# Half of a message loop's target rows by one-hot products in bf16 parts instead of indirect gathers

**Profile.** How to read it: one execution, slowest core, us unless ns; L and a number is a source line. 1 busy time by engine, 2 the same in 40 slices (tenths; PEclk the granted TensorE clock), 3 DMA queues, 4 the chain that set the end, 5 groups by cost and what they waited for, 6 DMA issues and landing times. The chain is left out here.

```text
span 10112.4 us, 165839 instructions
## 1 busy us (share of the span) xinstructions
PE 7731.4 (76%) x40546; PEld 6274.7 (62%) x40547; DVE 5069.1 (50%) x11567; ACT 2645.2 (26%) x4965; POOL 6837.6 (68%) x6771
## 2 busy tenths in 40 slices
PE   1688886777677776777777777999999936478887
PEld 0344445666566665666666665888888825367774
DVE  8532003444344443444344444888888848444442
ACT  3344441111111111111111112555555527211110
POOL 0466666777677776777777776777777755677770
PEclk5788886777777777777777777999999969688888
DMA  8444544222322224222222224888888835222224
GB/s 252 159 171 163 175 171 73 51 51 51 70 56 52 50 52 75 50 52 52 49 66 51 51 52 107 238 237 242 242 241 239 238 66 162 71 62 63 63 62 145
DMA packets 795928, 1155.20 MB, mean 114 GB/s; under 512 B 317271, under 2 KB 484955, under 8 KB 788035
## 3 DMA queue, kind: packets, MB, share of 16 engines
q1 hardware_dynamic: 314351, 633.76, 20.3%
q0 software_dynamic: 226304, 312.67, 13.8%
q10 hardware_dynamic: 255058, 206.29, 7.7%
HBM read 870.95 MB, written 281.10 MB: 114 GB/s over the span
## 5 line engine op out<-in xcount | busy, mean ns | idle before, releaser
L1174 POOL DMA_INDIRECT gx_l<-xr,gi_l x4160 | 4043.1, 972 | 1469.1 <-issue 875.8
L1863 PE MATMUL psum<-cw,xa 128*128 128x256 f32 x6656 | 1530.3, 386 | 20.1 <-DVE xa L1949 15.5
L1296 DVE TENSOR_TENSOR pre_s_l<-psum,gx_l 128x512 f32<-128x512 f32 x520 | 359.8, 692 | 2201.5 <-DMA gx_l<-xr,gi_l 2193.8
L1863 PEld LDWEIGHTS psum<-cw,xa 128*128 128x128 f32 x6656 | 1256.3, 193 | 234.1 <-issue 70.9
L1339 PE MATMUL psum<-ptab,oht 128*128 x6656 | 1161.3, 348 | 281.4 <-issue 218.2
L1339 PEld LDWEIGHTS psum<-ptab,oht 128*128 128x128 f32 x6656 | 1102.7, 259 | 373.1 <-issue 372.0
L852 POOL DMA_INDIRECT ein<-edge_rows,edge_at x832 | 805.6, 968 | 730.8 <-DMA edge_rows<-rows_e 305.6
L1283 DVE TENSOR_TENSOR xT<-xT,psum 64x128 f32 x3328 | 926.8, 278 | 649.6 <-DVE xT L1283 582.0
L1071 POOL DMA_INDIRECT counts<-pair_n,pair_at x832 | 898.0, 1079 | 353.1 <-issue 233.0
L1850 POOL DMA_INDIRECT gx<-xr,gi x832 | 888.2, 1068 | 351.4 <-issue 253.5
L1920 ACT COPY xT<-psum 32x512 f32<-32x512 f32 x1664 | 957.6, 575 | 367.1 <-PE psum L1888 349.2
(11 more groups left out here) (371 smaller groups left out, 9648.8 us busy)
## 6 DMA issues: line engine op xcount, KB each, us to landing
slots<-eo SPq DMA_DIRECT2D x208, 568.0 KB, 2.9
wkv<-slots ACTq DMA_DIRECT2D x208, 568.0 KB
kr<-keyrow_s SPq DMA_DIRECT2D x416, 256.0 KB
shb<-shT SPq DMA_DIRECT2D x1664, 64.0 KB
gx_l<-xr,gi_l POOLq DMA_INDIRECT x4160, 2.4
vtab<-kv ACTq DMA_DIRECT2D x208, 256.0 KB
v_in<-vtab SPq DMA_DIRECT2D x104, 512.0 KB, 3.5
counts<-zeros SPq DMA_DIRECT2D x25, 1600.0 KB, 6.9
```

What stands on the lines that cost most here:

```text
L1174: pool.indirect_dma_start(gx[j][:, c_, :], None, xr, bass.IndirectOffsetOnAxis(ap=gi[j][:, c_:c_ + 1], axis=0)).then_inc(rows_in[j][h].sem ...
L1863: ins = pe.matmul(bank[2 + p][:, t % 2 * OKV:(t % 2 + 1) * OKV], xa[j][:, c, t * P:(t + 1) * P], cw[:, c, :], start=c == 0, stop=c == KC - 1)
```

**Starting point.**

- median of 3 executions: 10096.73 us (10065.07 to 10106.77)
- profiled execution: 10114.18 us, span 10112.4 us
- PE busy: 7731.4 us (76%)
- weight loads (PEld): 6274.7 us (62%)
- DVE busy: 5069.1 us (50%)
- ACT busy: 2645.2 us (26%)
- POOL busy: 6837.6 us (68%)

**Computes.**

```python
def _L0_gnn_ref(h, edges, W_in, b_in, eW1, eb1, eW2, eb2, nW1, nb1, nW2, nb2, W_out, b_out):
    row, col = (edges[0], edges[1])          # source and target of each edge
    h = h @ W_in + b_in                      # N x 128
    def layer(hc, p):
        w1, b1, w2, b2, m1, c1, m2, c2 = p
        m = jnp.concatenate([hc[row], hc[col]], axis=1)
        m = jax.nn.silu(m @ w1 + b1)         # E x 64
        m = jax.nn.silu(m @ w2 + b2)
        agg = jax.ops.segment_sum(m, row, num_segments=N)
        z = jnp.concatenate([hc, agg], axis=1)
        z = jax.nn.silu(z @ m1 + c1)
        return (hc + (z @ m2 + c2), None)
    h, _ = jax.lax.scan(layer, h, (eW1, eb1, eW2, eb2, nW1, nb1, nW2, nb2))
    return h @ W_out + b_out
```

**Patch.** The entries by which the edges are sorted change: by block of sources, then by target. The tiles are then put in a new order, so that the last four of each turn's eight span at most two blocks of targets. For these four tiles the target row is no longer gathered: the table of target products is kept on the chip (`sq`), split once a layer into three bf16 parts that add up to it (`qs3`), and each tile takes its rows by one-hot products over two neighbouring blocks, all three parts in one product of 192 columns; VectorE adds the three parts with a reduction. The four other tiles are gathered as before. The keys of a turn are read with 1,536 instead of 1,024 columns.

```diff
+NEAR = 4
+SPAN = 2
-            step(dve.tensor_scalar(ai[:, 0:EC], src[:], NODES, ABOVE, ALU.logical_shift_left, ALU.bitwise_or))
+            step(dve.tensor_scalar(ibuf[:], ibuf[:], 7, ABOVE, ALU.logical_shift_left, ALU.bitwise_or))
+            step(dve.tensor_scalar(ai[:, 0:EC], src[:], 7, BLOCKS, ALU.logical_shift_right, ALU.logical_shift_left))
+            step(dve.tensor_tensor(ai[:, 0:EC], ai[:, 0:EC], ibuf[:], ALU.bitwise_or))
+            step(dve.tensor_scalar(ibuf[:], src[:], P - 1, None, ALU.bitwise_and))
...
+        def slots_dve(rows_):
+
+            at = {x: t_[:] for x, t_ in of_tile.items()}
+            step(dve.tensor_scalar(pads_in[:], rows_[:].bitcast(I32), 7, 2 ** NODES - 1, ALU.logical_shift_right, ALU.bitwise_and))
+            windows_dve()
...
+            step(dve.tensor_scalar(at["wide"], at["last"], float(SPAN * P), None, ALU.is_ge))
...
+            slots_set.at(dve.scalar_tensor_tensor(slot_i[:], four_i[:], float(NEAR), at["rank"], ALU.mult, ALU.add))
+            return counted
...
+        def place_rows_pool(rows_):
+            pool.wait_ge(slots_set.sem, slots_set.n)
+            pool.nop(nofuse=True)
+            for c in range(W):
+                rows_placed.at(pool.indirect_dma_start(
+                    placed_rows, bass.IndirectOffsetOnAxis(ap=slot_i[0:TURNS, c:c + 1], axis=0),
+                    rows_[0:TURNS, c * P:(c + 1) * P], None), 16)
+
+        def rows_back_sp():
+            sp.wait_ge(rows_placed.sem, rows_placed.n)
+            sp.nop(nofuse=True)
+            rows_back.at(sp.dma_start(rows_p[0:TURNS, :], placed_rows.rearrange("(q c) e -> q (c e)", c=W)), 16)
+            rows_back.at(sp.dma_start(firsts[:], placed_rows[:, 0:1].rearrange("t a -> a t"), allow_slow_non_contiguous=True), 16)
...
@@ edge_messages @@
+            near = NEAR if o == "s" else 0
+            fetched, keys_w = W - near, (W + near) * P
+            lookback = fetched // PAIR - 2
...
-                        for c_ in range(W):
+                        for c_ in range(fetched):
                             h = c_ // PAIR
                             if c_ % PAIR == 0 and (h >= 2 or k.has(0, 1)):
-                                s_, two_back = (0, rows_in[j][h - 2]) if h >= 2 else (1, rows_in[k.buf(1, AHEAD)][h + 2])
+                                s_, two_back = (0, rows_in[j][h - 2]) if h >= 2 else (1, rows_in[k.buf(1, AHEAD)][h + lookback])
...
+                    if near and k.fixed and k.t == 2:
+                        parts_dve()
...
-                        dve.tensor_scalar(oht[:], kr[j][:], lane[:, 0:1], None, ALU.is_equal).then_inc(oht_set.sem, 1)
+                        if near:
+                            for u, of in enumerate((lane, lane_next)):
+                                dve.tensor_scalar(near_oht[:, u, :], kr[j][:, W * P:keys_w], of[:, 0:1], None, ALU.is_equal)
+                        dve.tensor_scalar(oht[:], kr[j][:, 0:W * P], lane[:, 0:1], None, ALU.is_equal).then_inc(oht_set.sem, 1)
...
                         dve.wait_ge(local_done.sem, local_done.n + i + 1)
-                        for h in range(W // PAIR):
-                            dve.wait_ge(rows_in[r][h].sem, rows_in[r][h].n + k.uses(3, AHEAD) * (16 * PAIR))
                         if k.has(3, 2):
                             dve.wait_ge(pre_turned.sem, pre_turned.n + i - 1)
-                        dve.tensor_tensor(pre_s[j][:], bank[0][:, :], gx[r][:, :, :].rearrange("p t f -> p (t f)"), ALU.add).then_inc(pre_done.sem, 1)
+                        if near:
+                            for x in range(2):
+                                dve.tensor_reduce(pre_s[j][:, (2 + x) * P:(3 + x) * P].rearrange("p (t f) -> p t f", f=D),
+                                                  near_ps(x).rearrange("p (t s f) -> p t f s", t=2, s=3), AX.X, ALU.add)
+                        for h in range(fetched // PAIR):
+                            dve.wait_ge(rows_in[r][h].sem, rows_in[r][h].n + k.uses(3, AHEAD) * (16 * PAIR))
+                        if near:
+                            for x in range(2):
+                                ins = dve.tensor_tensor(pre_s[j][:, x * P:(x + 1) * P], fetched_ps(x),
+                                                        gx[r][:, 2 * x:2 * x + 2, :].rearrange("p t f -> p (t f)"), ALU.add)
+                        else:
+                            ins = dve.tensor_tensor(pre_s[j][:], bank[0][:, :], gx[r][:, :, :].rearrange("p t f -> p (t f)"), ALU.add)
+                        ins.then_inc(pre_done.sem, 1)
...
+        def parts_dve():
+
+            hi, mid, low = (qs3[:, :, x, :] for x in range(3))
+            step(dve.tensor_copy(hi, sq[:]))
+            step(dve.tensor_tensor(sq[:], sq[:], hi, ALU.subtract))
+            step(dve.tensor_copy(mid, sq[:]))
+            step(dve.tensor_tensor(low, sq[:], mid, ALU.subtract))
+
         def gather_p(i):
-            bl = blocks_of(pe, "s", i)
-            for t in range(W):
-                ins = pe.matmul(bank[0][:, t * D:(t + 1) * D], oht[:, t * P:(t + 1) * P],
-                                ptab[:, bass.ds(bl[t // PER["s"]] * D, D)], start=True, stop=True)
+
+            bl, win = blocks_of(pe, "s", i), windows_of(i)
+            for x in range(2):
+                for t in (2 * x, 2 * x + 1):
+                    at = x * 4 * 512 + 2 * 3 * D + t % 2 * D
+                    pe.matmul(PS[:, at:at + D], oht[:, t * P:(t + 1) * P], ptab[:, bass.ds(bl[t] * D, D)],
+                              start=t % 2 == 0, stop=True, skip_group_check=True)
+                for t in (2 * x, 2 * x + 1):
+                    at = x * 4 * 512 + t % 2 * 3 * D
+                    pe.matmul(PS[:, at:at + D], oht[:, (NEAR + t) * P:(NEAR + t + 1) * P], ptab[:, bass.ds(bl[NEAR + t] * D, D)],
+                              start=False, stop=True, skip_group_check=True)
+                    for u in range(SPAN):
+                        ins = pe.matmul(PS[:, at:at + 3 * D], near_oht[:, u, t * P:(t + 1) * P],
+                                        qs3[:].rearrange("p b s f -> p (b s f)")[:, bass.ds((win[t] + u) * (3 * D), 3 * D)],
+                                        start=False, stop=True, skip_group_check=True)
             return ins
```

More of the change, by code:

```diff
@@ L31 @@
 NET = 15
-IDS, NODES = 17, 12
+IDS, NODES, BLOCKS = 17, 12, 19
 ABOVE = 2 ** 30
@@ L76 @@
 NF = TILES["d"] // EW
-FAR = {o: struct.unpack("f", struct.pack("I", 0x7F000000 + first))[0] for o, first in (("d", NE), ("s", N))}
+FAR = {o: struct.unpack("f", struct.pack("I", 0x7F000000 + first))[0] for o, first in (("d", NE), ("s", N * P))}
 assert TILES["d"] % EW == 0 and 32 <= EMPTY and N + 63 < NPAD
 KQ = 16
+TURNS = TILES["s"] // W
+FETCHED = TURNS * (W - NEAR)
+KEYS = (W + NEAR) * P
+assert NEAR * 2 == W and NB * ((NB - 1) // SPAN) <= FETCHED and TILES["s"] % W == 0
 MQ = TILES["d"] // KQ
@@ L210, in constants_dve @@
             dve.tensor_copy(is_part[:], ident[0:3, 0:3])
+            dve.tensor_scalar(lane_next[:], lane[:], float(P), None, ALU.add)
         constants_pool()
@@ L236, in build @@
             blk[o] = sb(f"blk_{o}", [1, -(-TILES[o] // (PER[o] * P)) * P], I32)
+        placed_rows = dram("placed_rows", [TILES["s"], P])
+        window = sb("window", [1, TURNS * NEAR], I32)
+        lane_next = sb("lane_next", [P, 1])
         xn = sb("xn", [P, NB, D])
         xT = sb("xT", [D, NPAD])
-        xc = sb("xc", [P, CH * D])
         xr = dram("xr", [NPAD, D])
@@ L503, in network_dve, with last_turn_dve @@
                     within(2 ** j)
-            turn_over(NET - 1)
+            return here, there
+        def last_turn_dve(o, rows_, tiles_):
+            net_ready[o, NET - 1], net_from[o, NET - 1] = done.n, (rows_, tiles_)
             dve.wait_ge(net_kept.sem, kept_by(o, NET - 1, 1))
-            return there, here
         def network_pe(o, r):
@@ L603, in build @@
         offsets_dve("d", totals.n)
+        groups_dve()
         blocks_pe(gb_done.n)
@@ L607, in build @@
         in_rows, in_tiles = network_dve("d")
+        last_turn_dve("d", in_rows, in_tiles)
         edges_found = sig("edges_found")
@@ L643, in build @@
         zeros = tmp("zeros", [P, NPAD])
+        rows_p, firsts = tmp("rows_p", [P, CN]), tmp("firsts", [1, TILES["s"]])
+        later, window_i = tmp("later", [P, P]), tmp("window_i", [P, W], I32)
+        of_tile = {x: tmp("of_tile_" + x, [P, W]) for x in ("window", "last", "wide", "upto", "wide_rank", "near_rank", "over", "rank", "near")}
+        before_it, slot_i, four_i = tmp("before_it", [P, 3]), tmp("slot_i", [P, W], I32), tmp("four_i", [P, W], I32)
         copied, turned, evicted, product, stored = sig("copied"), sig("turned"), sig("evicted"), sig("product"), sig("stored")
@@ L726, in node_products @@
             kept_in = [sig(f"kept_in{j}") for j in range(2)]
-            rows_of = [qst[:], xc[:].rearrange("p (b f) -> p b f", f=D)]
             def out_of(i):
@@ L842, in gather_edges_pool @@
                 j = i % AHEAD
```

(120 more changed lines are left out.)

28 lines of the change are left out of this document (14 added, 14 removed).

**Effect.** The edit saved 11.0% of the run time.

The changed kernel takes 9067.17 us (median of 10 executions, 8934.19 to 9198.62) against 10097.27 us before: a ratio of 0.890, 95% interval 0.8865 to 0.8937. The last node update of the fourth layer, the end of the changed loops, comes 1,032 us earlier than before (5143.3 against 6175.3 us), and the first turn of the first layer 5 us later: all of the gain lies between these two points, in the four layers.

What follows compares the result with a forecast made beforehand. TensorE was to replace POOL as the limit, at 8.8 us a turn: 416 turns at 1.4 us less give 580 us, some 60 us come back, so 10097 - 520 is about 9580 us, range 9320 to 9880.

Steps and rivals of the forecast that it cites:

- POOL was the limit: Layers' message loop before the change: eight gathers at about 1.25 us each set a turn of 10.2 us.
- VectorE's work: Message loop: 5.8 us a turn before, some 7.5 us with the added one-hots, reductions and adds.
- TensorE's work and clock: Message loop: 7.1 us of work at full clock, 7.9 at 0.9, about 0.9 of waits; TensorE becomes the limit.
- the eight new ones: Added bf16 products of 192 columns on TensorE: 0.19 us each, 1.1 us a turn at full clock.
- the 8.8 us: Forecast turn of the changed message loop, set by TensorE at a clock of 0.9, waits included.
- the small costs: Table split at each layer's opening and tile sorting in the stage before: some 60 us given back.
- The way named to the other side: Message loop: clock near 0.75, longer one-hot-to-transposes chain exposed, turn 10.6 us, kernel 10300 us; slower given 0.08.

**Why the prediction was wrong: the clock rose to its upper level in most turns, and VectorE, not TensorE, became the limit.**

The prediction was that POOL's eight gathers set the turn of 10.2 us before, that without four of them TensorE at a granted clock of 0.9 would set a turn of 8.8 us, and that the kernel would take 9580 us (9320 to 9880). It takes 9067 us, about 510 us less. The main cause of the gain is the one named, POOL relieved of four gathers in each turn; how far the turn could then fall was misjudged. In about three quarters of the turns it falls to 7.27 us, which VectorE's work sets.

- **POOL was the limit: right.** With the new order of the edges but all eight tiles gathered, the kernel took 10074 us, 0.999 of before, and a turn 10.15 us, at a granted clock of 0.65 in one execution and 0.75 in another. Neither the order nor the clock moves a turn while eight gathers of 1.25 us have to be issued. With four gathers left out and nothing in their place, the kernel took 8456 us and a turn 6.2 us.
- **VectorE's work: right.** It was put at 7.5 us a turn. It is 7.27 us: the two near one-hots take 0.35 us each and, as they overlap, together 0.52 us of a turn, the reductions 0.54 us each (0.55 expected) and the two adds 0.27 us each (0.28 expected). The replacement itself costs this: with it and the clock held at 1.00 the kernel took 8887 us, without it 8456 us, 431 us or 1.04 us a turn.
- **TensorE's work and clock: the step that failed.** The sum was 7.1 us of work at full clock, 7.9 us at a clock of 0.9, plus 0.9 us of waits, 8.8 us, and this was to be the limit. In the stretches at 1.00 TensorE is busy 221.54 / 34.4 = 6.44 us a turn and idle for 0.83 us, while VectorE waits for no other engine. Two terms were off. The clock made 0.8 us of the error: it was taken as a mean that work is divided by, and it is not one number. For about three quarters of the turns it is 1.00 without a break; in the rest it alternates. The kernel before already did so: its eight gather products took 1.90 us in one turn and 3.38 us in the next, at a mean clock of 0.77. The work was too big by 0.7 us: the gather products of a turn, near ones included, take 2.57 us by the timeline at 1.00, where the eight old ones take 1.99 us with four gathers left out, so the eight new ones add 0.58 us and not 1.1. With the clock alone put right the same sum gives 8.0 us a turn and about 9240 us, still too much.
- **In the slow turns the 8.8 us were close, in part by luck.** In the rest of the turns, at the start of the layers, the clock alternates between its two levels at a mean of 0.79, and a turn takes 9.05 us; the prediction's own terms give 7.1 / 0.79 + 0.9 = 9.9 us at that mean. After an idle time of 1.8 us ahead of the gather the eight passes of the products with `w2` take 2.08 us instead of 1.16 us, the sums come late, VectorE waits for them, and its one-hots for the next turn but one come late again. All 416 turns at that pace would be (9.05 - 7.27) x 416 = 740 us above the 8887 us measured with the clock held: 9630 us, near the prediction.
- **The long wait ahead of the gather drives this, shown by filling it.** Three needless products there, 0.66 us of added work on TensorE a turn, left no single wait over 0.5 us once a layer's loop was under way, where the change has waits of up to 1.2 us at 1.00 and of 2.0 us in the alternation. The clock was then 1.00 from the first full stretch of each layer on, and the kernel took 8887 us (ratio 0.882, interval 0.880 to 0.884, against 0.890, 0.8865 to 0.8937, for the change). Taking four of the eight near products away, with VectorE's work unchanged, did the opposite: the waits were up to 2.0 us long, the clock stayed at 0.80 in all layers, a turn took 8.74 us, and the kernel 9453 us. The amount of work does not decide it: with four gathers left out and nothing in their place TensorE had least to do, 5.9 us a turn, waited at most 1.0 us at a time, and held 0.96 to 1.00. Nor is VectorE's lateness the larger part of the wait: of 1.83 us in a slow turn, 1.49 us lie between the finished one-hots and the first product, and the profile names no releaser for them. The Trainium skill, "TensorE: Matmul & The Clock Gate", section "What's actually happening", says: "the default state is throttled, and activity releases the throttle". The trace with the needless products agrees, at 1.00 where the change alternates at 0.79. The Trainium skill, on the same page, section "HAM oscillation — how this bites in real kernels", tells of a loop whose clock falls again in every wait for a transfer. The alternation of 2.08 and 1.16 us is of that kind, but no transfer is waited for here.
- **The sum nearly closes.** At 1.00 throughout, (10.15 - 7.27) x 416 = 1198 us should go, less the small costs below; with the clock held, 10079 - 8887 = 1192 us went. The profiled execution of the change loses 9079 - 8887 = 192 us of that, which is some 108 of 416 turns at 9.05 instead of 7.27 us; in its trace such stretches add up to about 900 us, some 100 turns.
- **The small costs were too high.** The split of the table and the sorting were put at 60 us. The first turn starts 5 us later than before, and the split is four operations of 1.8 us a layer, 29 us in all.

The way named to the other side, a clock that stays near 0.75 with a turn of 10.6 us, did not come about; the clock does stay low for a time, but at 9.05 us a turn.

Left open: what ends the alternation, after some 400 us in the first two layers and about 100 us or less in the last two. That the spread of the change's executions comes from how long it lasts is likely, but only one of them has a trace. With the near one-hots taken off VectorE a turn at 1.00 fell by 0.25 us and not by their 0.52 us; 0.22 us of the difference are idle time of VectorE ahead of its first block add, for which the profile names no releaser.

**What to carry to other kernels.**

When the engine that paces a loop is relieved, work out the next limit at both levels of TensorE's clock: once with each TensorE operation at its duration at the upper level, once for a loop that alternates. Don't divide by a mean clock; read from the rows which pace the loop can hold, and look at the idle time ahead of TensorE's first operation of a turn. A mean between the levels, such as 0.77, can hide an alternation: look for one operation with two durations in successive turns. If a loop lies between the two paces, filling that idle time can be worth more than removing work: here 0.66 us of needless products a turn gave 1 to 2%, and removing useful products cost 4 to 5%.

**What was not expected of the hardware.**

- One execution of the kernel with the new order alone had a granted clock of 0.75 in the second network, where TensorE was busy for all of 250 us, against 0.99 in others; it took 10619 us, and ten others of the same kernel 10064 to 10091. The kernel was the same; the cause is not known.
- With the change, TensorE's first gather product starts about 1.5 us after its one-hots are there (one-hots done at 3102.36, product at 3103.89 us; 1.49 us in a slow turn), and about 1.0 us after them in the kernel before (3416.58 and 3417.60 us). This gap, and not a late VectorE, is most of the wait in which the clock falls. A turn now reads twelve table positions for the products and read eight; that this is the cause was not tested.
